# Rebuilding the part behind attention: a slot table for the expert inputs, experts in pairs, feed-forward in small pieces

## The diff under test

The tables of DRAM slots go. A second one-hot product on TensorE (fill_slots) turns the table of kept tokens into a table by slot, with the token and the place of the output for each of the 2560 slots; GpSimd gathers the inputs of two experts (5 groups of 128 rows) straight from the rows in DRAM. VectorE chooses the experts of the first 60 blocks of tokens during the last steps of attention, and of the last 4 behind it. The prefix over blocks moves ahead of the count product, which adds it. All the one-hot value tiles are made by VectorE, where GpSimd made half. The bias fb2 is added by a product of three bf16 rows on TensorE, not by additions on VectorE and GpSimd. The loops are unrolled; hidden pieces of the feed-forward alternate between two PSUM banks; the experts run between the last feed-forward steps; the kept rows are combined in four parts of 2, 3, 3 and 2 groups. Cut to its core:

```diff
...
-HALF_GROUPS = KEPT_GROUPS // 2
...
-OPENING = 2
-RANK_FF = EXPERTS // 2
-COMPACT_FF = 3
-FILL_FF = 4
+EARLY_BLOCKS = (BATCH - 2) * QB
+COMBINED = ((0, 2), (2, 5), (5, 8), (8, 10))
...
-                sp.dma_start(xslot_dram[rows, :].rearrange("(p c) d -> p (c d)", p=P),
-                             empty_slots[:, :, :].rearrange("p c d -> p (c d)")).then_inc(xslot_zero, 16)
...
+            def place_fb2():
+                sp.wait_ge(fb2_split, 5)
+                sp.dma_start(fb2_rows[:, :], fb2_parts[:, :, :]).then_inc(fb2_rows_in, 16)
...
-            def load_inputs(h):
-                rows = xslot_rows[bass.ds(h.n, 1)].rearrange("o r d -> (o r) d")
-                sp.dma_start(xg[h.par][:, 0:FULL, :], rows[0:FULL * P, :].rearrange("(s p) d -> p s d", p=P)
-                             ).then_inc(xg_dma[h.par], 16)
-                sp.dma_start(xg[h.par][0:LAST_ROWS, FULL, :], rows[FULL * P:CAP, :]).then_inc(xg_dma[h.par], 16)
...
+            load_x1(0)
+            load_x1(1)
+            for e in range(2):
+                load_w1(e)
+                load_w2(e)
+            for m in range(10):
+                load_x1(m + 2)
...
+            def hidden(m, *pieces):
+
+                for c in pieces:
+                    if m >= 1 or c >= 2:
+                        pe.wait_ge(gelu_sb, m * FC + (c - 1))
+                    pe.matmul(ff_hidden_bank[c % 2][:, :], fw1[:, c * P:(c + 1) * P], x1T_all[:, m * WIDE:(m + 1) * WIDE],
                               start=True, stop=True).then_inc(h_ps, 1)
...
+                    hidden(0, 0)
...
+                    hidden(0, 1)
...
+                    hidden(0, 2, 3)
+                    hidden(1, 0)
...
+            def ff_out(m, *blocks):
+
+                if blocks[0] == 0:
+                    if m >= 2:
+                        pe.wait_ge(ln2, m * 10 - 19)
+                    if m == 0:
+                        pe.wait_ge(fb2_rows_in, 16)
+                    if m == 1:
+                        pe.wait_ge(lg_sb, BATCH)
+                    pe.matmul(ff_out_bank[m % 2][:, :], ones_bf[0:3, :],
+                              fb2_rows[:, :].rearrange("p (o d) -> p o d", o=1).to_broadcast([3, WIDE // P, D]),
+                              start=True, stop=False)
+                    pe.wait_ge(gelu_sb, m * FC + FC)
+                for s in blocks:
                     for c in range(FC):
-                        mm = pe.matmul(bank[4 + m.par][:, s * D:(s + 1) * D], hT[m.par][:, c, s * P:(s + 1) * P],
-                                       fw2[:, c, :], start=(c == 0), stop=(c == FC - 1))
-                mm.then_inc(ff_ps, 1)
-
-            def count(n):
-
-                pe.wait_ge(elig_sb, n + 1)
-                pe.matmul(count_bank[:, 0:NBLK], minus_later[:, :], eligible[:, :], start=True, stop=True)
-                pe.matmul(count_bank[:, NBLK:2 * NBLK], ones_bf[:, :], eligible[:, :],
-                          start=True, stop=True).then_inc(count_ps, 1)
...
+            def count(e):
+
+                pe.wait_ge(elig_sb, 2 * e + 1)
+                pe.matmul(rank_bank[e % 2][:, 0:NBLK], minus_later[:, :], eligible[e % 2][:, :], start=True, stop=False)
+                pe.wait_ge(elig_sb, 2 * e + 2)
+                pe.matmul(rank_bank[e % 2][:, 0:NBLK], ones_bf[:, :], reached_by[e % 2][:, :],
+                          start=False, stop=True).then_inc(count_ps, 1)
 
...
+            def fill_slots(k):
+
+                pe.wait_ge(slot_hot_sb, 2 * k + 2)
+                for i in range(k * KEPT_GROUPS, (k + 1) * KEPT_GROUPS):
+                    mm = pe.matmul(slot_bank[:, 0:SLOT_VALUES * ALL_SLOT_GROUPS], slot_row_hot[:, i, :],
+                                   slot_val_hot[:, i, :, :], start=(i == 0), stop=(i == TOP_K * KEPT_GROUPS - 1))
+                mm.then_inc(slot_ps, 1)
+
+            def transpose_inputs(e):
+
+                pair, odd = divmod(e, 2)
+                groups = range(3, PAIR_GROUPS) if odd else range(3)
+                pe.wait_ge(xg_dma[odd][pair % 2], (pair // 2 + 1) * 16 * len(groups))
+                if e == 0:
+                    pe.wait_ge(compact, 1)
+                else:
+                    pe.wait_ge(xgT_sb, e)
+                for s in groups:
+                    mm = pe.transpose(xgT_bank[:, (s - groups[0]) * P:(s - groups[0] + 1) * P], xg[pair % 2][:, s, :],
+                                      ident[:, :])
...
+            ff_out(7, 0, 1, 2, 3)
+            hidden(9, 0, 1, 2, 3)
+            fill_slots(0)
+            ff_out(8, 0, 1, 2)
+            fill_slots(1)
+            ff_out(8, 3)
+            hidden(10, 0, 1, 2, 3)
+            ff_out(9, 0, 1, 2, 3)
+            hidden(11, 0, 1)
+            transpose_inputs(0)
+            transpose_inputs(1)
+
+            expert_hidden(0)
+            hidden(11, 2, 3)
+            expert_out(0)
+            expert_hidden(1)
+            ff_out(10, 0, 1)
+            expert_out(1)
+            ff_out(10, 2, 3)
+            transpose_inputs(2)
+            transpose_inputs(3)
+            hidden(12, 0, 1, 2, 3)
+
+            expert_hidden(2)
+            ff_out(11, 0, 1)
+            expert_out(2)
+            expert_hidden(3)
+            ff_out(11, 2, 3)
+            expert_out(3)
+            transpose_inputs(4)
+            transpose_inputs(5)
+            hidden(13, 0, 1, 2, 3)
+            ff_out(12, 0, 1)
+
+            expert_hidden(4)
+            ff_out(12, 2, 3)
+            expert_out(4)
+            expert_hidden(5)
+            hidden(14, 0, 1)
+            expert_out(5)
+            transpose_inputs(6)
+            transpose_inputs(7)
+            hidden(14, 2, 3)
+            ff_out(13, 0, 1, 2, 3)
+
+            expert_hidden(6)
...
+                    clear_path()
+                    relative_logits(early)
+                    first_candidates(early)
...
+                    first_choice(early)
...
+                    second_candidates(early)
...
+            second_choice(early)
...
+            relative_logits(late)
+            first_candidates(late)
+            first_choice(late)
+            second_candidates(late)
+            second_choice(late)
...
+            def rank_tokens(e):
+
+                at = e * RANK_STEPS
+                rank = rank_bank[e % 2][:, 0:NBLK]
+                dve.wait_ge(count_ps, e + 1)
+                dve.scalar_tensor_tensor(over[:, :], rank, float(CAP), eligible[e % 2][:, :], ALU.is_gt,
+                                         ALU.mult).then_inc(ranks, 1)
+                dve.wait_ge(ranks, at + 1)
+                dve.tensor_tensor(in_path[:, :], in_path[:, :], over[:, :], ALU.subtract).then_inc(ranks, 1)
+                dve.tensor_tensor(keep[:, :], eligible[e % 2][:, :], over[:, :], ALU.subtract).then_inc(ranks, 1)
+                dve.wait_ge(ranks, at + 3)
+                find_eligible(e + 1)
+                dve.scalar_tensor_tensor(slot_in[:, e, :], rank, float(e * CAP - 1), keep[:, :], ALU.add,
+                                         ALU.mult).then_inc(ranks, 1)
...
+            def residual_sum(m):
+
+                dve.wait_ge(ff_ps, m + 1)
+                dve.wait_ge(x1_in_dma[m % 2], 16 * (m // 2 + 1))
+                if m >= 2:
+                    dve.wait_ge(out_sb, m * 4 - 4)
+                dve.tensor_tensor(resid2[m % 2][:, :, :], ff_out_bank[m % 2][:, :], x1_in[m % 2][:, :, :],
+                                  ALU.add).then_inc(ln2, 1)
...
+            rank_tokens(0)
+            dve.wait_ge(prob_sb, 1)
+            dve.tensor_reduce(best[:, :], by_block(prob), AX.X, ALU.add).then_inc(top2, 1)
+            dve.wait_ge(top2, R2 + 1)
+            dve.reciprocal(top[:, :], best[:, :]).then_inc(top2, 1)
+            residual_sum(0)
+
+            rank_tokens(1)
+            dve.wait_ge(top2, R2 + 2)
+            dve.tensor_tensor(prob[:, :, :], prob[:, :, :], spread(top), ALU.mult).then_inc(top2, 1)
...
+            def hot_chunk(n):
...
+                if n >= 2:
+                    dve.wait_ge(hot_used, n - 1)
...
+                hot_values(dve, n)
+
+            hot_chunk(0)
+            hot_chunk(1)
+            ff_residual(3)
+            hot_chunk(2)
+            hot_chunk(3)
+            ff_residual(4)
+            hot_chunk(4)
+            hot_chunk(5)
+            ff_residual(5)
+            hot_chunk(6)
+            hot_chunk(7)
...
+            def hot_slots(k):
+                of = slice(k * groups, (k + 1) * groups)
+                dve.tensor_tensor(slot_row_hot[:, of, :],
+                                  iota[:, :].rearrange("p (o r) -> p o r", o=1).to_broadcast([P, groups, P]),
+                                  slot_row[:, of].rearrange("p (i o) -> p i o", o=1).to_broadcast([P, groups, P]),
+                                  ALU.is_equal).then_inc(slot_hot_sb, 1)
+                dve.tensor_tensor(slot_val_hot[:, of, :, :],
+                                  slot_vals[:, :, k, :].rearrange("p v (i o) -> p i v o", o=1).to_broadcast(
```

(294 more changed lines are left out.)

807 lines of the change are left out of this document (379 added, 428 removed).

## The computation

```python
x = layernorm(x + attention(x))                    # 8192 tokens, 128 wide
probs = softmax(xf @ Wr)                           # 8 experts
scores, experts = top_k(probs, 2)
scores = scores / maximum(scores.sum(-1), 1e-9)
y_fb = gelu(xf @ fw1 + fb1) @ fw2 + fb2            # 128 -> 512 -> 128, all tokens
y, fb_mask = 0, False
for e in range(8):
    assign = experts == e
    eligible = assign.any(-1) & ~fb_mask
    rank = cumsum(eligible) - 1
    keep = eligible & (rank < 320)
    overflow = eligible & ~keep
    fb_mask = fb_mask | overflow
    y = where(overflow, y_fb, y)
    idx = nonzero(keep, size=320)
    y_e = gelu(xf[idx] @ W1[e] + b1[e]) @ W2[e] + b2[e]
    y = y.at[idx].add(y_e * (w_e[idx] * valid))
out = layernorm(x + y)
```

## Baseline

| | us |
|---|---|
| kernel before, median of 3 runs | 755.19 |
| lowest, highest | 752.43, 755.5 |
| the profiled execution, its own time | 755.54 |
| its span in the trace | 753.8 |
| TensorE busy (matmuls) | 618.2 (82%) |
| VectorE busy | 491.6 (65%) |
| ScalarE busy | 406.7 (54%) |
| GpSimd busy | 375.5 (50%) |

### One profiled run, no edit

How to read it: one execution, slowest core, us unless ns; L and a number is a source line. 1 busy time by engine, 2 the same in 40 slices (tenths; PEclk the granted TensorE clock), 3 DMA queues, 4 the chain that set the end, 5 groups by cost and what they waited for, 6 DMA issues and landing times.

```text
span 753.8 us, 21388 instructions
## 1 busy us (share of the span) xinstructions
PE 618.2 (82%) x6860; PEld 409.4 (54%) x6860; DVE 491.6 (65%) x1349; ACT 406.7 (54%) x869; POOL 375.5 (50%) x653
## 2 busy tenths in 40 slices
PE   1177989999999999999999998876799679889800
PEld 0034556666666666666666665534566457657600
DVE  7265767887888878878788886315969954222150
ACT  0104657776777767777777776725464225453300
POOL 7003445655555565555655556511233577734534
PEclk9978999999999999999999999978999989989955
DMA  2334453342333323323233331001121035335320
GB/s 62 82 104 111 118 148 87 80 97 73 87 80 79 89 74 87 79 75 93 73 85 81 79 84 33 18 8 35 43 83 43 28 97 149 96 101 147 94 78 30
DMA packets 99092, 60.14 MB, mean 80 GB/s; under 512 B 20774, under 2 KB 89242, under 8 KB 99024
## 3 DMA queue, kind: packets, MB, share of 16 engines
q1 hardware_dynamic: 97000, 55.78, 28.4%
q0 software_dynamic: 2048, 3.80, 1.6%
HBM read 32.05 MB, written 27.71 MB: 79 GB/s over the span
## 4 chain that ended last, share of the span: by engine, by line
PE 55%; DVE 13%; SPq 9%; issue 8%; POOL 5%; DMA 4%; ACT 4%; ACTq 0%; DVEq 0%; POOLq 0%
PE bank L775 11%; PE bank L739 8%; PE bank L790 7%; SPq L560 4%; PE bank L794 3%; PE bank L985 3%; PE bank L971 3%; PE bank L820 3%; PE bank L835 2%; SPq L545 2%; PE bank L843 2%; PE bank L752 2%; DMA stacked_parts<-parts 2%; DVE V L1454 2%; PE bank L807 2%
## 5 line engine op out<-in xcount | busy, mean ns | idle before, releaser
L1590 POOL TENSOR_SCALAR_AFFINE_SELECT probs<-probs 128x256 f32<-128x256 f32 (+1 forms) x384 | 191.2, 503 | 200.2 <-ACT probs L1019 191.9
L1019 ACT ACTIVATE probs<-bank 128x512 f32<-128x512 f32 x384 | 216.0, 599 | 59.8 <-PE bank L775 59.6
L1249 DVE TENSOR_REDUCE row_max<-bank 128x2 f32<-128x512 f32 (+8 forms) x384 | 193.1, 551 | 43.3 <-PE bank L752 40.6
L775 PE MATMUL bank<-q_ring,KM 128*128 128x256 bf16 (+1 forms) x1024 | 143.2, 249 | 12.2 <-DMA q_ring<-shift_out 7.3
L775 PEld LDWEIGHTS bank<-q_ring,KM 128*128 128x128 bf16 x1024 | 70.6, 98 | 73.7 <-issue 33.5
L739 PE MATMUL bank<-KM,q_ring 128*32 128x512 bf16 (+6 forms) x1536 | 97.0, 341 | 12.0 <-DMA KM<-stacked_parts 7.2
L790 PE MATMUL bank<-probs,V 128*32 128x256 f32 x1024 | 81.5, 391 | 1.9 <-POOL probs L1590 1.9
L843 PE MATMUL bank<-x1T_all,fw 128*128 (+1 forms) x128 | 63.6, 643 | 3.7 <-ACT KM L1032 3.3
L901 PEld LDWEIGHTS bank<-fw,KM 128*128 128x128 f32 x512 | 59.9, 193 | 7.6 <-issue 4.7
L901 PE MATMUL bank<-fw,KM 128*128 128x128 f32 x512 | 61.6, 278 | 2.4 <-ACT KM L1032 1.4
L1110 ACT ACTIVATE y_out<-resid,minus_mean,rstd 128x128 f32<-128x128 f32 x64 | 26.3, 483 | 65.6 <-POOL minus_mean L1631 65.5
(11 more groups left out here) (179 smaller groups left out, 991.5 us busy)
## 6 DMA issues: line engine op xcount, KB each, us to landing
stacked_parts<-parts SPq DMA_DIRECT2D x128, 64.0 KB, 2.1
KM<-stacked_parts SPq DMA_DIRECT2D x128, 48.0 KB
q_ring<-stacked_parts SPq DMA_DIRECT2D x96, 48.0 KB
x_in<-in_L_attn_x SPq DMA_DIRECT2D x32, 128.0 KB, 2.2
stacked_parts<-parts SPq DMA_DIRECT2D x32, 128.0 KB, 1.9
x_rows<-x SPq DMA_DIRECT2D x32, 128.0 KB, 1.9
x_in<-x_rows SPq DMA_DIRECT2D x16, 256.0 KB, 2.9
out<-y_out SPq DMA_DIRECT2D x16, 256.0 KB, 2.4
```

The source lines that it names most:

```text
L775: mm = pe.matmul(score_ps[i % 2][:, h * width:(h + 1) * width], KM[b.mod][:, first + h, j, kb * P:(kb + 1) * P], QS[b.mod][:, j, kb * P:T] ...
L1019: act.activation(probs[:, i, :], score_ps[i % 2][:, :], ACT.Exp, scale=SCALE).then_inc(p_sb, 1)
L1249: reduced = dve.tensor_reduce(row_max[:, s, g0:g0 + count], max_ring[u % 2][:, at:at + count * keys].rearrange("p (g k) -> p g k", k=keys) ...
L1590: pool.affine_select(out=diag, in_=diag, pattern=[[0, heads], [1, P]], compare_op=ALU.is_ge, fill=0.0, base=0, channel_multiplier=-1).then ...
```

## Measured

Change in run time: +0.36%.

| | us |
|---|---|
| kernel before, median of 20 runs | 754.75 |
| changed kernel, median of 20 runs | 756.96 (754.27 to 761.67) |
| ratio to before, 95% interval | 1.0036 [1.0021, 1.005] |
| span of the profiled execution | 754.6 (before 753.8) |

The change made the kernel slower by 0.36%, where 742 us, 1.7% faster, had been forecast. These are the lines of the chain of waits that answer to the earlier trace rows: start us, us, what.

The account below looks back on a forecast made before the run. The prediction took VectorE's chain of expert choice, ranks and compaction to hold back TensorE's last matmul. Matmuls ending 11 us earlier and a tail 2 us shorter gave 753.8 - 11 - 2, about 741 traced, 742 timed; range 726 to 757.

Parts of the forecast that it names:

- the gate: Start of the first transposes of expert inputs, put near 612 us from VectorE's slot table and GpSimd's gathers.
- VectorE's chain of choice, ranks and compaction: Behind attention, from 516.8 to 606.2 us in the kernel before; claimed to hold back TensorE's last matmul.
- The early choice: Choosing experts for 60 of 64 blocks during attention, where VectorE is idle, claimed to shorten its chain by 12 us.
- Fewer operations for each rank: In VectorE's ranking of tokens, claimed to shorten its chain by perhaps 5 us more.
- all one-hot values on VectorE: In the compaction, claimed to lengthen VectorE's chain by about 9 us, at some 1.1 us a tile.
- The slot table: Built by VectorE after the compaction, claimed to add about 10 us and to stand near 604 us.
- the gathers: GpSimd's fetch of expert inputs, between the slot table near 604 us and the first transposes near 612 us.
- The work behind the gate: TensorE's remaining feed-forward halves, experts and transposes after the first transposes may start, put at 90 us, ending near 702 us.
- The bias products: Adding fb2 on TensorE, claimed to cost about 3 us, partly before the first transposes of expert inputs.
- The part behind the last matmul: Write, read back and combination of the kept rows at the end, put at 39 us against 41.0 before.
- The named way to the other side: VectorE's in-order queue delays first transposes 15 us, mixed steps stall TensorE on GpSimd: 760 us; slower given 0.13.

## Looking back

### Why the prediction was wrong

The main cause: the rebuild wins about as much as was forecast, and the order of ScalarE's program gives it all back. In the stage that ranks the tokens, each group of gelus was written behind the normalisation of an older feed-forward step. That normalisation waits for GpSimd and VectorE, and VectorE computes its variance only behind its rank rounds and the preparation of the compaction. TensorE waited 20.6 us for gelus. With nothing changed but three gelus put ahead of three normalisations, those waits were 2.6 us and the kernel took 740.6 us instead of 757.0, against 754.2 us for the kernel before in the same round of runs.

- The step that failed is the gate, the moment at which the first transposes of expert inputs start. The sum took it at 612 us from VectorE's work and GpSimd's gathers alone, and put TensorE's own waits on the way there at nothing. It came at 617.4 us. The trace has TensorE idle 11.4 us ahead of the hidden products at 564.7 us, and 3.9 and 2.6 us ahead of two others, each time for a gelu; VectorE's rank rounds and one-hot tiles then waited for TensorE in turn. With the three gelus first the gate came at 598.9 us. So the held gelus moved it by 18.5 us, and without them it lay 13 us ahead of the forecast, because other terms of the sum were wrong too.
- In the kernel before the hidden products had four banks to fill and waited 3.3 us in all for gelus; the changed kernel has two, so that the third piece already needs a gelu of the same step. The diff showed both, the order and the banks, and the sum had neither. Only the order was tested by itself.
- That VectorE's chain of choice, ranks and compaction bounded the kernel before was right. The early choice was put at 12 us and was worth some 8 to 10. From the logits of the last batch to the first eligible tokens, those that the first expert may take, the traces have 12.3 us before and 4.6 after; with the choice taken back, and the gelus first, the kernel was 1.3% or about 10 us slower, and TensorE's first count product waited 8.0 us for VectorE.
- The sum had nothing for the end of attention, which came 6.6 us earlier (last logits at 510.0 us instead of 516.6). In the kernel before, the whole first hidden step, 5.3 us, stood on TensorE ahead of the last router product but one (507.9 us), and VectorE finished the statistics of the last batch only behind the copy of its result; the changed kernel cuts the step into pieces, and has that product at 502.6 us. No run changes this alone.
- Fewer operations for each rank were put at 5 us; with the new order of the stage they gave far more. From the first eligible tokens to the first one-hot tile VectorE took 52.5 us before, 44.2 in the changed kernel, where it waited for the held count products, and 34.3 with the gelus first: 18 us less, not 5.
- That all one-hot values on VectorE would lengthen the path by 9 us was wrong. At 1.1 us for a tile, the four tiles that GpSimd gives up are 4.4 us. And the tiles took VectorE 22.1 us for twelve before and 19.7 us for sixteen after: beside GpSimd's tiles its own had taken up to 3.1 us, alone they take 1.2. In the compaction (565 to 606 us) TensorE was busy for all 41 us, and VectorE waited 6.0 us for it to take the chunks. With the gelus first TensorE waited 3.8 us for the first tiles and for none after them.
- The slot table was put at 10 us behind the last compaction product and took 13.9, and the gathers at 8 and took 9.1. The table was ready at 608.3 us, 4 us later than the 604 of the forecast; but the forecast's own terms, 12 and 5 off and 9 and 10 on, take the 606.2 us of before to 608, not to 604.
- The work behind the gate was put at 90 us and took 98.5 (617.4 to 715.9 us). TensorE was busy for 88.6 of them, so the work was right and the 10 us of idle time were left out; 9.0 of these are transposes and a first expert product that wait for VectorE's copies. The bias products were put at 3 us; they were busy for 6.4 us, and without them the kernel was about 4 us faster.
- The part behind the last matmul was put at 39 us and took 38.7.
- The named way to the other side had 760 us, close to the 757.0 measured, with a gate near 627 us (measured 617.4) and the last matmul near 718 (measured 715.9). VectorE's in-order queue is one link of the measured chain, as it said; but the chain runs through the order of ScalarE's queue ahead of the gate, and the stalls behind the gate were for VectorE's copies and not for GpSimd. With these copies moved ahead of two residuals the waits behind the gate fell by 4.9 us and the median by 2.4 us only.

With the waits for gelus gone the forecast of 742 us is met at 740.6. That is partly luck, as errors of opposite sign cancel: the gate then comes 13 us before the forecast, and from there to the last matmul it takes 100.0 us instead of 90.

The Trainium skill says in "Trainium Architecture — The Big Picture", section "Inside one NeuronCore", that each engine has its own instruction stream and that they meet only in semaphores. The trace agrees, and shows what it leads to where a stream runs in the order written: the gelu at 563.9 us had its input by 553.2 us, and ran only when the normalisation written ahead of it had run.

### What to carry to other kernels

When pieces of several chains are interleaved by hand, follow each wait through every queue that it passes: a piece that the busiest engine needs must not stand behind a piece whose inputs another engine makes late. Count the PSUM banks with it: with two of them the third piece needs a gelu of its own step, with four it needed one of the step before (by the program; no run here tells the banks from the order). A finer interleave that moves work earlier on three engines can be undone by the order of the fourth, and the waits of the busiest engine by releaser show it in one line (here 20.6 us for ScalarE's gelus).

### What the runs showed of the hardware

Waiting cost TensorE more than the wait. The granted clock was 0.78 on average from 540 to 565 us, where it was busy for 10.1 of 25 us, and 1.00 in the stretch from 503 to 518 us. The two hidden pieces behind the 11.4 us wait took 3.52 us at a granted clock of 0.56, near the lower of its two levels, 1.2 GHz; the two ahead of it took 1.96 us at 1.00, the level of 2.4 GHz. The Trainium skill says in "TensorE: Matmul & The Clock Gate", Part 1, that the throttled clock is the default and that activity releases it; by that, the trace agrees. With the gelus first three such slow pairs, 1.6 us each, were gone, and one wait of 3.8 us was followed by 1.4 us of slower products.

Work on GpSimd slowed VectorE. In the kernel before, the same one-hot tile took VectorE 1.15 us with GpSimd idle and 3.14 us beside a tile of GpSimd (chain of waits; start us, us):

```profile
584.56 1.15 DVE val_hot L397
...
587.91 3.14 DVE val_hot L397
```

GpSimd's tile ran from 587.6 to 589.9 us.

So moving GpSimd's four tiles to VectorE made VectorE's share of them shorter in sum, 19.7 us instead of 22.1.
